# A cross-attention kernel on eight cores: a second order of steps and PSUM banks

## What was changed

All tables of step numbers and of banks are replaced by those of another run of the same search, and the first queries (`Q_AT`, sequence 0) are put ahead of the first text keys (`FIRST_AT`). The instructions are the same in kind, size and number; only their order on each engine and their PSUM banks differ. The rows below are those of the loads, the key path, the first entries of the queries, and the end.

```diff
-LD_TXT = ((18, 23, 42, 28),)
-LD_WK = ((7, 68, 12, 72),)
-LD_WK_IP = ((177,),)
-LD_WQ = ((16,),)
-LD_OBJ = ((182,),)
-LD_IP = ((52,),)
+LD_TXT = ((23, 28, 38, 33),)
+LD_WK = ((79, 103, 99, 108),)
+LD_WK_IP = ((74,),)
+LD_WQ = ((7,),)
+LD_OBJ = ((255,),)
+LD_IP = ((68,),)
...
-LD_WV = ((33,),)
-LD_WV_IP = ((361,),)
-LD_WV_OBJ = ((529,),)
-LD_WV_OTH = ((604,),)
-LD_WO = ((328,),)
+LD_WV = ((63,),)
+LD_WV_IP = ((347,),)
+LD_WV_OBJ = ((606,),)
+LD_WV_OTH = ((508,),)
+LD_WO = ((142,),)
...
-LD_X = ((7,), (57,), (119,), (276,), (367,), (586,), (655,), (812,))
+LD_X = ((12,), (52,), (131,), (269,), (421,), (544,), (679,), (943,))
...
-HI_WK = ((64, 132, 136, 146),)
-HI_TXT = ((102, 119, 162, 187),)
-LO_WK = ((69, 137, 171, 175),)
-LO_TXT = ((119, 124, 167, 192),)
-FIRST_AT = ((125, 187, 200, 222),)
-HI_WQ = ((123,),)
-LO_WQ = ((142,),)
+HI_WK = ((142, 175, 201, 208),)
+HI_TXT = ((112, 146, 150, 153),)
+LO_WK = ((163, 180, 206, 213),)
+LO_TXT = ((130, 151, 155, 159),)
+FIRST_AT = ((185, 198, 212, 247),)
+HI_WQ = ((65,),)
+LO_WQ = ((76,),)
...
-IP_AT = ((312, 328, 343),)
-SMALL_AT = ((299,),)
+IP_AT = ((269, 302, 318),)
+SMALL_AT = ((334,),)
...
-LATE_AT = ((376, 393, 427),)
-V_AT = ((235, 252, 410, 463, 481, 498, 565, 583, 669),)
+LATE_AT = ((401, 418, 529),)
+V_AT = ((284, 347, 435, 453, 470, 550, 567, 589, 672),)
...
-X_AT = ((79,), (224,), (300,), (474,), (559,), (661,), (792,), (953,))
-X_LOW = ((89,), (234,), (310,), (500,), (569,), (674,), (802,), (1041,))
-Q_AT = ((154, 173, 213), (270, 280, 289), (367, 444, 454), (524, 538, 547), (622, 632, 650), (704, 752, 761), (825, 900, 933), (1078, 1150, 1174))
+X_AT = ((90,), (187,), (289,), (448,), (551,), (655,), (776,), (997,))
+X_LOW = ((100,), (197,), (339,), (458,), (561,), (665,), (811,), (1061,))
+Q_AT = ((131, 150, 169), (228, 237, 259), (373, 382, 392), (488, 497, 507), (615, 634, 644), (737, 756, 765), (842, 911, 970), (1108, 1117, 1173))
...
-RES_LOAD = ((1015,), (1063,), (1125,), (1384,), (1467,), (1626,), (1798,), (1823,))
-OUT_STORE = ((1096,), (1351,), (1421,), (1597,), (1756,), (1794,), (1878,), (1907,))
+RES_LOAD = ((796,), (999,), (1123,), (1356,), (1551,), (1627,), (1804,), (1824,))
+OUT_STORE = ((1095,), (1271,), (1437,), (1598,), (1775,), (1795,), (1886,), (1914,))
...
-FIRST_BANK = (((0, 1, 2),),)
-IP_BANK = (((0,), (3,), (4,)),)
+FIRST_BANK = (((2, 3, 4),),)
+IP_BANK = (((1,), (2,), (3,)),)
...
-END = 1908
+END = 1915
```

More of the change, by code:

```diff
@@ L96 @@
-LD_BIAS = ((647,),)
-LD_X = ((7,), (57,), (119,), (276,), (367,), (586,), (655,), (812,))
-V_STORE = ((332, 378, 523, 574, 580, 627, 672, 679, 692),)
-HI_WK = ((64, 132, 136, 146),)
-HI_TXT = ((102, 119, 162, 187),)
-LO_WK = ((69, 137, 171, 175),)
-LO_TXT = ((119, 124, 167, 192),)
-FIRST_AT = ((125, 187, 200, 222),)
-HI_WQ = ((123,),)
-LO_WQ = ((142,),)
[L106 to L122, removed]
-IP_AT = ((312, 328, 343),)
-SMALL_AT = ((299,),)
-SMALL_COPY = ((320,),)
-TURN_AT = ((361,),)
-LATE_AT = ((376, 393, 427),)
-V_AT = ((235, 252, 410, 463, 481, 498, 565, 583, 669),)
@@ L129 @@
-V_COPY = ((278, 357, 429, 495, 500, 575, 641, 645, 688),)
-CLEAR_V = ((377,),)
-CLEAR_M = ((73,),)
-X_AT = ((79,), (224,), (300,), (474,), (559,), (661,), (792,), (953,))
-X_LOW = ((89,), (234,), (310,), (500,), (569,), (674,), (802,), (1041,))
-Q_AT = ((154, 173, 213), (270, 280, 289), (367, 444, 454), (524, 538, 547), (622, 632, 650), (704, 752, 761), (825, 900, 933), (1078, 1150, 1174))
+LD_TXT = ((23, 28, 38, 33),)
[3 more added lines that the diff above has]
+LD_OBJ = ((255,),)
@@ new lines @@
+LD_IP = ((68,),)
+LD_SMALL = ((91,),)
+LD_ORDER = ((47,),)
+LD_OTH = ((147,),)
+LD_LATE = ((156,),)
+LD_IDENT = ((42,),)
+LD_DEN = ((329,),)
+LD_BCAST = ((690,),)
+LD_HALVES = ((7,),)
+LD_SHIFT = ((514, 152),)
+LD_WV = ((63,),)
[3 more added lines that the diff above has]
+LD_WO = ((142,),)
+LD_BIAS = ((659,),)
+LD_X = ((12,), (52,), (131,), (269,), (421,), (544,), (679,), (943,))
+V_STORE = ((353, 451, 501, 538, 555, 625, 631, 644, 702),)
+HI_WK = ((142, 175, 201, 208),)
@@ new lines @@
+HI_TXT = ((112, 146, 150, 153),)
[4 more added lines that the diff above has]
+LO_WQ = ((76,),)
+HI_IP = ((221,),)
+LO_IP = ((233,),)
+HI_WIP = ((162,),)
+LO_WIP = ((217,),)
+HI_LATE = ((338,),)
+LO_LATE = ((374,),)
+HI_WV = ((231,),)
+LO_WV = ((247,),)
+HI_WVIP = ((456,),)
+LO_WVIP = ((484,),)
+HI_WO = ((310,),)
+LO_WO = ((410,),)
+MIX_WO = ((765,),)
+K_HIGH = ((261, 265, 268, 286, 322, 335, 375, 424, 445, 547),)
+K_REST = ((266, 270, 342, 346, 367, 371, 394, 476, 480, 610),)
@@ new lines @@
+K_MID = ((306, 319, 349, 353, 378, 381, 398, 481, 559, 619),)
+K_LOW = ((311, 324, 354, 362, 388, 397, 402, 538, 582, 653),)
+IP_AT = ((269, 302, 318),)
+SMALL_AT = ((334,),)
+SMALL_COPY = ((362,),)
+TURN_AT = ((367,),)
+LATE_AT = ((401, 418, 529),)
+V_AT = ((284, 347, 435, 453, 470, 550, 567, 589, 672),)
+V_COPY = ((304, 407, 454, 472, 534, 590, 606, 614, 688),)
+CLEAR_V = ((332,),)
+CLEAR_M = ((274,),)
+X_AT = ((90,), (187,), (289,), (448,), (551,), (655,), (776,), (997,))
+X_LOW = ((100,), (197,), (339,), (458,), (561,), (665,), (811,), (1061,))
@@ L135 @@
+Q_AT = ((131, 150, 169), (228, 237, 259), (373, 382, 392), (488, 497, 507), (615, 634, 644), (737, 756, 765), (842, 911, 970), (1108, 1117, 1173))
 Q_HIGH = (
-    (201, 206, 262), (285, 309, 314), (378, 456, 465), (536, 595, 626), (648, 655, 688), (835, 843, 849), (947, 964, 1023), (1089, 1180, 1185),
+    (157, 195, 211), (243, 301, 325), (400, 418, 427), (499, 508, 518), (663, 689, 695), (840, 856, 889), (941, 947, 984), (1120, 1131, 1223),
 )
 Q_LEFT = (
-    (208, 264, 271), (299, 332, 346), (385, 463, 472), (601, 612, 633), (661, 668, 711), (852, 879, 943), (961, 974, 1084), (1106, 1203, 1209),
+    (164, 227, 241), (250, 308, 333), (408, 426, 434), (583, 589, 596), (699, 710, 789), (848, 898, 905), (953, 960, 1090), (1179, 1199, 1239),
@@ L140 @@
 )
 Q_MID = (
-    (215, 272, 278), (334, 340, 367), (461, 470, 486), (631, 634, 640), (670, 675, 760), (864, 929, 998), (1029, 1032, 1162), (1177, 1237, 1287),
+    (205, 248, 252), (298, 356, 359), (415, 433, 442), (609, 623, 626), (755, 800, 861), (864, 919, 958), (1044, 1047, 1137), (1186, 1251, 1255),
 )
 Q_LOW = (
-    (277, 285, 292), (339, 353, 372), (479, 486, 493), (640, 647, 654), (717, 724, 765), (885, 950, 1015), (1034, 1162, 1170), (1181, 1242, 1323),
+    (234, 257, 315), (361, 368, 375), (480, 487, 494), (625, 633, 687), (782, 833, 866), (925, 940, 973), (1083, 1116, 1185), (1246, 1264, 1271),
@@ L146 @@
 )
 Q_LOAD = (
-    (269, 287, 293, 299, 306, 312), (321, 389, 396, 402, 408, 462), (472, 497, 504, 510, 561, 567), (749, 762, 768, 774, 781, 787),
-    (855, 861, 868, 887, 893, 899), (982, 988, 994, 1003, 1020, 1026), (1142, 1148, 1154, 1166, 1187, 1231), (1268, 1275, 1281, 1291, 1298, 1332),
+    (219, 225, 231, 256, 262, 323), (334, 340, 359, 365, 372, 384), (495, 574, 581, 587, 593, 600), (758, 764, 770, 777, 783, 790),
+    (845, 852, 858, 866, 872, 899), (986, 993, 1003, 1061, 1067, 1074), (1161, 1194, 1207, 1213, 1220, 1226),
@@ L150 @@
+    (1298, 1305, 1311, 1336, 1343, 1349),
 )
 K_LOAD = (
-    (416, 422, 428, 435, 449, 455), (443, 478, 485, 491, 535, 554), (517, 542, 548, 597, 610, 621), (666, 685, 736, 742, 755, 793),
-    (906, 912, 918, 925, 931, 937), (), (1193, 1199, 1206, 1212, 1218, 1225),
+    (408, 414, 432, 438, 457, 463), (444, 470, 476, 482, 519, 561), (489, 525, 531, 568, 612, 618), (638, 667, 673, 695, 741, 747),
+    (905, 911, 918, 924, 930, 937), (), (1142, 1148, 1154, 1188, 1201, 1232),
 )
 MAX_AT = (
-    (516, 520, 534, 557, 561), (603, 607, 641, 646, 662), (682, 686, 692, 719, 747), (834, 842, 853, 861, 865), (986, 990, 1100, 1111, 1120),
@@ L157 @@
-    (1133, 1146, 1160, 1170, 1183), (1291, 1295, 1314, 1319, 1323), (1373, 1408, 1478, 1488, 1500),
+    (516, 520, 525, 546, 585), (607, 611, 630, 653, 657), (685, 689, 693, 729, 747), (830, 851, 857, 885, 894), (983, 988, 1043, 1047, 1090),
+    (1140, 1161, 1169, 1185, 1189), (1296, 1300, 1320, 1324, 1328), (1438, 1453, 1457, 1461, 1496),
 )
 MAXIMA = (
-    (522, 534, 546, 563, 579), (609, 621, 648, 660, 672), (691, 703, 715, 727, 754), (840, 852, 864, 876, 888), (992, 1004, 1107, 1119, 1131),
@@ L161 @@
-    (1142, 1154, 1166, 1178, 1196), (1297, 1309, 1321, 1333, 1345), (1380, 1420, 1486, 1498, 1510),
-)
[L163 to L167, removed]
@@ L168 @@
-MT_COPY = ((619,), (719,), (818,), (1046,), (1170,), (1270,), (1412,), (1551,))
-M_LOAD = ((634,), (728,), (830,), (1055,), (1178,), (1304,), (1425,), (1559,))
+    (522, 546, 558, 570, 594), (617, 629, 641, 661, 673), (691, 703, 715, 735, 753), (836, 865, 877, 891, 903), (990, 1008, 1061, 1077, 1099),
+    (1154, 1167, 1179, 1191, 1203), (1302, 1314, 1326, 1338, 1350), (1448, 1460, 1472, 1484, 1516),
+)
+MAX_HIGH = ((607,), (686,), (773,), (917,), (1113,), (1229,), (1410,), (1529,))
+MAX_LEFT = ((611,), (694,), (777,), (921,), (1123,), (1235,), (1414,), (1547,))
@@ L170 @@
```

(79 more changed lines are left out.)

## The program it belongs to

```python
def _sdpa(q, k, v):
    s = jnp.einsum('bhqd,bhkd->bhqk', q, k) * scale
    return jnp.einsum('bhqk,bhkd->bhqd', jax.nn.softmax(s, axis=-1), v)
q = _heads(hidden_states @ to_q_w)                               # (64, 256, 320) @ (320, 320)
h_txt = _sdpa(q, _heads(ehs_txt @ to_k_w), _heads(ehs_txt @ to_v_w))                  # rows 0-76
h_obj = _sdpa(q, _heads(ehs_obj @ to_k_object_w), _heads(ehs_obj @ to_v_object_w))    # rows 77-80
h_oth = _sdpa(q, _heads(ehs_oth @ to_k_others_w), _heads(ehs_oth @ to_v_others_w))    # rows 81-84
h_ip = _sdpa(q, _heads(ehs_ip @ to_k_ip_w), _heads(ehs_ip @ to_v_ip_w))               # rows 85-119
out = _merge(h_txt) + _merge(h_obj) + _merge(h_oth) + _merge(h_ip)
out = out @ to_out_w + to_out_b + hidden_states
```

## Baseline

| what | value |
|---|---|
| time, median of 3 runs | 208.42 us (205.73 to 209.56) |
| profiled execution: its own time | 205.51 us |
| its span, slowest core (cores: 199.4 to 203.7) | 203.7 us |
| PE busy | 180.0 us (88%) |
| VectorE busy | 147.3 us (72%) |
| ScalarE busy | 122.8 us (60%) |
| GpSimd busy | 105.6 us (52%) |
| DMA, mean over the span | 171 GB/s |

### Profiler output for the unedited kernel

One profiled execution on the slowest core, in us unless ns is written; L12 is line 12 of the kernel. 1 busy time (PEld: TensorE's weight loads), 2 busy tenths in 40 slices (PEclk: granted clock), 3 DMA queues, 4 the chain that ended last, 5 costly groups with the idle time before them and its releaser, 6 DMA issues.

```text
span 203.7 us, 5133 instructions; the slowest of 8 cores (199.4 to 203.7 us)
## 1 busy us (share of the span) xinstructions
PE 180.0 (88%) x1906; PEld 149.8 (74%) x1906; DVE 147.3 (72%) x274; ACT 122.8 (60%) x301; POOL 105.6 (52%) x156
## 2 busy tenths in 40 slices
PE   0059998999999599989989999999999999999973
PEld 0049996999997477866858679786976967788643
DVE  0336171879687836269968999979999979599941
ACT  3448459776126728995893498494784858741320
POOL 0301299905635960457378537849216466743381
PEclk9999999999999969999999999999999999999999
DMA  7899947899898933764767555946455223102423
GB/s 167 232 302 322 320 132 209 219 259 204 218 253 263 240 101 68 226 179 140 223 186 202 137 187 168 204 133 163 151 166 121 76 62 130 42 12 93 132 68 129
DMA packets 25729, 34.82 MB, mean 171 GB/s; under 512 B 3448, under 2 KB 21328, under 8 KB 25680
## 3 DMA queue, kind: packets, MB, share of 16 engines
q1 hardware_dynamic: 24696, 31.91, 56.1%
q10 hardware_dynamic: 1008, 2.58, 4.6%
HBM read 15.55 MB, written 3.85 MB: 95 GB/s over the span
## 4 chain that ended last, share of the span: by engine, by line
PE 60%; DMA 15%; POOL 10%; ACT 6%; DVE 3%; issue 2%; SPq 2%; POOLq 0%; ACTq 0%
PE banks L849 8%; PE banks L680 7%; PE banks L836 7%; PE banks L825 6%; PE banks L862 6%; DMA wk_land<-in_wk 6%; PE banks L800 6%; DMA oth_land<-in_wv 4%; PE banks L771 4%; PE banks L875 3%; PE banks L878 3%; PE banks L775 3%; POOL x_lo L1120 3%; POOL q_rest L1128 2%; DMA xres<-in_x 2%; ACT p_sb L976 2%
## 5 line engine op out<-in xcount | busy, mean ns | idle before, releaser
L1100 DVE TENSOR_TENSOR p_sb<-banks,p_sb 120x512 f32<-120x512 f32 x80 | 49.4, 677 | 4.8 <-PE banks L849 4.7
L1086 DVE TENSOR_REDUCE m_sb<-banks 128x8 f32<-128x616 f32 x80 | 45.8, 613 | 9.5 <-PE banks L800 9.4
L976 ACT ACTIVATE p_sb<-banks 120x512 f32<-120x512 f32 x80 | 43.2, 610 | 6.8 <-PE banks L825 6.0
L1128 POOL TENSOR_TENSOR q_rest<-q_rest,q_part 112x256 f32<-112x256 f32 x24 | 18.6, 782 | 18.7 <-ACT q_rest L942 18.5
L1172 POOL TENSOR_TENSOR att_lo<-t_raw,att_hi 128x256 fp32r<-128x256 f32 x24 | 17.3, 732 | 18.6 <-ACT t_raw L1005 18.2
L825 PE MATMUL banks<-q_stack,k_stack 108*120 108x256 bf16 x160 | 24.7, 276 | 0.1
L800 PE MATMUL banks<-k_stack,q_stack 96*128 96x120 bf16 x320 | 22.2, 219 | 1.8 <-ACT p_sb L976 0.6
L849 PE MATMUL banks<-inv_stack,bcast_sb 96*120 96x256 bf16 x160 | 22.8, 275 | 0.4 <-issue 0.3
L771 PE MATMUL banks<-x_hi,wq_hi 128*112 128x256 f32 x72 | 20.1, 307 | 3.3 <-DVE wq_lo L1036 2.6
L1132 POOL TENSOR_TENSOR q_part<-q_rest,q_part 112x256 bf16<-112x256 f32 x24 | 17.6, 748 | 9.9 <-ACT q_part L946 9.8
L800 PEld LDWEIGHTS banks<-k_stack,q_stack 96*128 96x128 bf16 x320 | 18.3, 99 | 6.0 <-issue 2.3
(11 more groups left out here) (101 smaller groups left out, 401.6 us busy)
## 6 DMA issues: line engine op xcount, KB each, us to landing
q_stack<-q_part SPq DMA_DIRECT2D x48, 168.0 KB, 3.1
xres<-in_x SPq DMA_DIRECT2D x8, 320.0 KB, 3.5
out<-xres SPq DMA_DIRECT2D x8, 320.0 KB, 2.4
x_sb<-in_x_t SPq DMA_DIRECT2D x8, 256.0 KB, 4.0
k_stack<-k_blk SPq DMA_DIRECT2D x24, 78.8 KB, 4.0
k_stack<-k_blk SPq DMA_DIRECT2D x12, 157.5 KB, 3.6
inv_stack<-inv_part SPq DMA_DIRECT2D x24, 64.0 KB, 2.4
q_stack<-m_t SPq DMA_DIRECT2D x8, 168.0 KB, 3.9
```

Of the source, the lines that this page charges most:

```text
L976: nc.scalar.activation(p_pair(n), pair("scores", b, u), ACT.Exp, scale=SCALE).then_inc(exp_done, 1)
L1086: nc.vector.tensor_reduce(dst(first, first + 1), src[:, :, :, at:at + n], AX.X, ALU.max)
L1100: nc.vector.tensor_tensor(p_pair(n), pair("spread", b, u), p_pair(n), ALU.mult).then_inc(p_done, 1)
L1128: nc.gpsimd.tensor_tensor(q_rest[:, c, :], q_rest[:, c, :], q_part[:, b % QP, 0, c, :], ALU.subtract).then_inc(q_left, 1)
```

## Measured

The kernel now needs 1.0% more time.

| | first order | second order |
|---|---|---|
| median of 20 runs each | 206.63 us (204.81 to 209.56) | 208.54 us (206.32 to 211.23) |
| ratio to the first order | 1 | 1.0101, 95% interval 1.0069 to 1.0133 |
| the profiled execution's own time | 205.51 us | 209.58 us |
| spans of its cores | 199.4 to 203.7 us | 198.7 to 207.8 us |
| PE busy, slowest core | 180.0 us (88%) | 181.8 us (88%) |

The second order is slower by 1.0%. Their spans are 205.1, 198.7, 202.8 and 206.1 us, in the mean 203.2 us, against 201.3 us for the eight cores of the first order.

The account below looks back on a forecast made before the run. The prediction took TensorE to bound the kernel, so order changes only its idle time. From 208.4 us, start +2, middle -2, end 0 and +0.2 for new short waits gave 208.6 us, range 204.6 to 213.0.

Parts of the forecast that it names:

- The start: Before the first text keys: wk loads issued behind wq's conversion and 672 KB of ip key weights; 1 to 3 us more idle, +2.
- The middle: Values of the two small segments: their weight load stands 96 steps earlier, so the 2.2 us wait should go, -2 us.
- The end: Last sequence: its residual is loaded late, 4.84 us of load; sequence and gap are kept, so 0 us change.
- The strongest way to the other side: Keys wait for wk, TensorE idles 5 us at the start, later banks add 1 us: about 213 us; slower by over 2%: 0.24.

## Looking back

### Why the prediction's time was right and its reasons only in part

The forecast was 208.6 us and no visible change; the second order took 208.54 us, where the first took 206.63 us over 20 runs each: 1.0% slower, within 2% but clear of noise. That the forecast hit the time to 0.1 us is luck, as two errors cancelled in it. It was built on 208.42 us, the median of three runs of the first order, 1.8 us above that of twenty. And its sum of changes was +0.2 us where +1.9 us were measured.

- **What bounds it** was put right: TensorE has the same work in both orders, and only its idle time can change. In the traces it is idle for 22.4 us in the first order (mean of eight cores) and 24.6 us in the second (mean of its cores 4 to 7), and busy for 178.8 and 178.6 us. The prediction left out the clock, which lengthens the work itself behind a wait: at its lower level, 1.2 GHz, a matmul of 128x256 takes 0.21 us instead of 0.12. The granted clock stood there for 6.8 us per core before 100 us in the second order and 0.4 us in the first. But both orders open at the lower pace as well, which the clock's records leave out. In all TensorE was busy at that pace for 7.6 us in the first order and 8.9 us in the second. By the 0.21 and 0.12 us this is an estimated 0.6 us, and the rest of the busy time was shorter by more. On a single core it can weigh more: of the 7.4 us between the shortest and the longest of those cores 4 to 7, 5.1 us are idle and 2.3 us busy time. In 12 executions of the second order, 20 core spans with a mean clock of 0.995 or more average 202.2 us, 47 around 0.99 203.5 us, 19 around 0.98 204.2 us, and 10 below 0.978 206.1 us; waits and low clock come together there, so this does not separate them.
- **The start, +2 us.** The reason given was that the wk loads are issued behind the conversion of wq and behind 672 KB of ip weights. They were: the first one was there at 13 to 18 us. The two first waits of TensorE sum to 14.5 us against 13.2 us, so +1.3 us, and half of that lies in the second wait, for wk, 3.7 us against 3.0. The other half is in the first, for x, 10.8 us against 10.2: asking for wq and x first did not start TensorE sooner. At the first score maxima 0.9 us of the loss is left. With the second order's start and the first order's rest the kernel took 1.0087 (1.0040 to 1.0134) of the first order, with the parts exchanged 1.0034 (0.9987 to 1.0080). The mechanism was right and its size about half of what was said.
- **The middle, -2 us: this step failed.** It looked at one wait of one core, 2.2 us for the value weights of the small segments, and found that load issued 96 steps earlier. Over the eight cores of the first order that wait is 0.9 us in the mean, so there was less to win. The step needs a second load, the object value weights, which the second order issues 77 steps later, and on cores 4 to 7 TensorE now waits 0 to 2.7 us for that one, again 0.9 us in the mean. And the same SyncE queue has all the other copies. The last key copy of the second sequence was issued 4.7 us after the first maxima instead of 4.0, and took 6.4 us to land instead of 4.7. TensorE waited 1.0 to 3.5 us for it on every core, and the stretch between the first two sequences' maxima grew from 9.3 to 11.1 us. From there to the first denominators 0.6 us came back. So this term was +1.3 us instead of -2. Why the copy took longer to land is not shown.
- **The end, 0 us,** was right: from the first denominators to the end it is 118.3 us in the first order and 118.0 us in the second.
- **The strongest way to the other side**, 5 us of idle time at the start and 213 us, did not come; no run exceeded 211.23 us.

The main cause is idle time of TensorE before the first denominators, 19.2 us against 16.8: a row of waits for copies that the second order issues or lands late, in the first 75 us. It is not one copy. Issuing the wk loads at once gave 1.0111 of the first order's time, the object key weights early 1.0101, both 1.0112, the two key copies early 1.0101: each removed or shortened its own wait, and TensorE waited elsewhere. With all three the kernel took 1.0035 (0.9978 to 1.0092), no longer distinguishable from the first order, but hardly from the second either, whose interval is 1.0069 to 1.0133. With a fourth load moved, the object value weights, it was at 1.0124 (1.0041 to 1.0207): a store that a bank hung on landed later, with the DMA engines full.

What is shown: the stretch in which the loss lies (all kernels need 118.0 to 118.6 us behind it), that it is idle time on cores 4 to 7, and what ended each wait. What is not shown: that the three copies are the whole loss, as the interval of that run also holds 0.9%; and a fixed division between waiting and clock. With the second order's start and the first order's rest the trace has, up to the first denominators, 1.7 us more idle and 1.3 us more busy time than the first order, and these are single executions.

### What to carry to other kernels

When a schedule is changed, don't cost the one wait that it mends. List, for each DMA queue, what each user waits for in order, and look for the copies that moved behind others; with the DMA engines full, moving one forward moves another back. Look at both loads of a step that waits for two, and at all cores: a wait of 2.2 us on the slowest was 0.9 us in the mean. At each longer wait of TensorE, look at the granted clock behind it, and split the difference of two spans into idle and busy time before giving the clock a share. And a baseline of three runs that differ by 1.9% isn't a baseline for a change of 1%.

### What was not expected of the hardware

- Until the clock's first record, 20.4 us into the first order, the views print a granted clock of 1.00 while the matmuls of 128x256 stand 0.21 us apart, as at the lower level. The length of a matmul tells the pace there.
- Cores of one execution differ in their clock though they run the same program: of cores 4 to 7 of the second order, 5 and 6 had it lowered for 3.4 us before 60 us, 4 and 7 for 6.8 us at the same place.
- They differ in their loads too: cores 4 to 7 of the second order start the fourth wk conversion between 20.0 and 24.8 us, and wq lands on them between 4.6 and 7.7 us. In the first order the fourth conversion spreads over only 14.2 to 15.5 us. A load issued behind a landing adds that landing's spread to its own.
- A copy of keys holds the SyncE queue for 0.56 us or more, and between 44 and 70 us the issues stand mostly back to back, 22.9 of the 26 us on core 7: there the place in the queue, not the landing, sets much of when a copy starts.
